# A four-layer graph network on one core: the relational products in fp32 instead of bf16 pieces

### What does this kernel compute?

```python
h = jnp.maximum(_layernorm(x, axis=-1), 0.0)
T = jnp.einsum('ne,reo->rno', embeddings, weights[l])      # 18 relations, 64 x 64 each
m0 = T[rel0, idx0] + biases[l][rel0]
m1 = T[rel1, idx1] + biases[l][rel1]
m = jnp.concatenate([m0, m1], axis=0)
d = jnp.concatenate([idx0, idx1], axis=0)
s = jax.ops.segment_sum(m, d, num_segments=N)
cnt = jax.ops.segment_sum(jnp.ones((d.shape[0],), m.dtype), d, num_segments=N)
hidden = jnp.where(cnt[:, None] > 0, s / jnp.maximum(cnt, 1.0)[:, None], 0.0)
x = x + hidden
```

### What does the change do?

`H` is turned in fp32 by one product with the fp32 identity, ACT copies 64 rows of 128 columns, and row 65 of the turned tile is ones. The weights with the bias as their row 65 are loaded in fp32 (`w_rel`), and each of the three column groups is one fp32 product. The pieces of `H`, of the weights and of the bias go, and with them GpSimd's part of the stage, the cuts on ACT and DVE, and the bf16 identity and ones. PE's loop over the tiles is written out in place of a hardware loop.

```diff
--- before.py
+++ after.py
@@ -205,7 +205,6 @@
         lane_base = sb("lane_base", [P, 1])
         lane_sign = sb("lane_sign", [P, 2 * 7])
         ident = sb("ident", [P, P])
-        ident_b = sb("ident_b", [P, P], BF16)
         ones = sb("ones", [P, P])
         upto = sb("upto", [P, P])
         strict = sb("strict", [P, P])
@@ -237,9 +236,7 @@
             step(dve.scalar_tensor_tensor(chain[:, :], length, float(TILES - 1), same[:, :], ALU.is_ge, ALU.mult))
             seen()
 
-        W, rest_w, B, rest_b = (Z[:, k * 2 * REL * F:(k + 1) * 2 * REL * F] for k in range(4))
-        b_1 = Z[:, 8 * REL * F:9 * REL * F].bitcast(BF16)
-        cut_a, cut_v, w_in = sem("cut_a"), sem("cut_v"), sem("rel_w")
+        w_in = sem("rel_w")
 
         ln_v, ln_a, ln_out = sem("ln_v"), sem("ln_a"), sem("ln_out")
         ln_steps = 12
@@ -250,9 +247,7 @@
         pool_passed, pe_passed, sp_passed, act_passed = (
             sem("pool_passed"), sem("pe_passed"), sem("sp_passed"), sem("act_passed"))
         weights = ExitStack()
-        w_00, w_11, w_20, b_parts = (weights.enter_context(nc.sbuf_tensor(n, [P, 2 * REL * F], BF16))
-                                     for n in ("w_00", "w_11", "w_20", "b_parts"))
-        ones_b = weights.enter_context(nc.sbuf_tensor("ones_b", [P, P], BF16))
+        w_rel = weights.enter_context(nc.sbuf_tensor("w_rel", [F + 1, 2 * REL * F], FP32))
         with ExitStack() as st:
             def tmp(name, shape, dt=FP32):
                 return st.enter_context(nc.sbuf_tensor(unique(name), shape, dt))
@@ -292,7 +287,6 @@
                         step(pool.affine_select(out=t[:, :], in_=t[:, :], compare_op=ALU.not_equal, fill=fill,
                                                 base=base, pattern=[[-1, P]], channel_multiplier=1))
 
-                    step(pool.memset(ones_b[:, :], 1.0))
                     for t in (ident, shift, wrap):
                         step(pool.memset(t[:, :], 0.0))
                     step(pool.memset(ones[:, :], 1.0))
@@ -360,7 +354,7 @@
                     seen()
                     step(dve.scalar_tensor_tensor(high_i, high_i, 18, code_i, ALU.logical_shift_left,
                                                   ALU.bitwise_or))
-                    dve.wait_ge(cst, 13)
+                    dve.wait_ge(cst, 12)
                     for k in range(7):
                         step(dve.tensor_scalar(bits_i[:, k:k + 1], lane_i[:, :], k, 1, ALU.arith_shift_right,
                                                ALU.bitwise_and))
@@ -373,7 +367,6 @@
                         step(dve.memset(t[:, TILES:LANE], PAD_KEY))
                     split(src_i, ia, ib)
                     step(dve.scalar_tensor_tensor(by_dst["row"][:, 0:TILES], ia, float(NT), ib, ALU.mult, ALU.add))
-                    step(dve.tensor_copy(ident_b[:, :], ident[:, :]))
 
 
             run = sem("run")
@@ -616,12 +609,7 @@
                     sp.wait_ge(dst_read, in_x // (2 * CH))
                     sp.wait_ge(dst_kept, 1)
                     sp.dma_start(X[:, :, :], x3).then_inc(ldx, 16)
-                    sp.wait_ge(keys_in, 32)
-                    sp.wait_ge(cut_v, 1)
-                    for h in range(2):
-                        sp.dma_start(W[h * F:h * F + F, :], w0[0:F, :]).then_inc(w_in, 16)
-                    for row in (0, 32, 64):
-                        sp.dma_start(B[row:row + 1, :], w0[F:F + 1, :]).then_inc(w_in, 16)
+                    sp.dma_start(w_rel[:, :], w0).then_inc(w_in, 16)
 
                 @block.gpsimd
                 def _(pool):
@@ -865,24 +853,12 @@
                             ends(by_src)
                         elif c in (8, 9):
                             spread(dve, normed, c - 8)
-                            if c == 9:
-                                dve.memset(B, 0.0).then_inc(cut_v, 1)
                         elif c in (10, 11):
                             scale(dve, normed, c - 10)
                         elif c == 12:
                             ends(by_dst)
                             for t, m in ((by_dst["same"], same_max), (by_dst["chain"], chain_max)):
                                 step(dve.tensor_scalar(m[:, :], t[:, :], 1.0, BIG, ALU.subtract, ALU.mult))
-                            dve.wait_ge(cut_a, 2)
-                            dve.tensor_tensor(rest_w, W, w_00[:, :], ALU.subtract).then_inc(cut_v, 1)
-                            dve.tensor_tensor(rest_b, B, b_parts[:, :], ALU.subtract).then_inc(cut_v, 1)
-                        elif c == 13:
-                            dve.wait_ge(cut_a, 6)
-                            dve.wait_ge(cut_v, 3)
-                            dve.tensor_tensor(w_20[0:F, :], rest_w[0:F, :], w_11[0:F, :], ALU.subtract
-                                              ).then_inc(cut_v, 1)
-                            dve.tensor_tensor(b_parts[64:65, :], rest_b[64:65, :], b_1[64:65, :], ALU.subtract
-                                              ).then_inc(cut_v, 1)
                     settle(src_sums, src_got, src_blk[:, :], out_end_i, pre_kept, NCH)
 
 
@@ -917,17 +893,6 @@
                             square(c - 6)
                         elif c in (9, 10):
                             root(c - 9)
-                        elif c == 11:
-                            act.wait_ge(w_in, 5 * 16)
-                            act.activation(w_00[:, :], W, ACT.Copy).then_inc(cut_a, 1)
-                            act.activation(b_parts[:, :], B, ACT.Copy).then_inc(cut_a, 1)
-                        elif c == 12:
-                            act.wait_ge(cut_v, 3)
-                            act.activation(w_11[:, :], rest_w, ACT.Copy).then_inc(cut_a, 1)
-                            act.activation(b_1, rest_b, ACT.Copy).then_inc(cut_a, 1)
-                            act.wait_ge(cut_a, 4)
-                            act.activation(w_20[F:P, :], w_00[F:P, :], ACT.Copy).then_inc(cut_a, 1)
-                            act.activation(b_parts[32:33, :], b_1[32:33, :], ACT.Copy).then_inc(cut_a, 1)
 
                 @block.tensor
                 def _(pe):
@@ -1101,97 +1066,48 @@
 
 
             BY_ACT = REL
-            hs_ready = sem("hs_ready")
+            unit_row = sem("rel_unit")
             hT_psum, hT_ready = sem("hT_psum"), sem("hT_ready")
             m_ready, p_dve, p_act, x_in = sem("m_ready"), sem("p_dve"), sem("p_act"), sem("rel_x")
             summed, paired = sem("rel_summed"), sem("rel_paired")
             with ExitStack() as st:
                 def tmp(name, shape, dt=FP32):
                     return st.enter_context(nc.sbuf_tensor(unique(name), shape, dt))
-                rest = tmp("rest", [P, F])
-                hp = tmp("hp", [P, 2, 3, F], BF16)
-                hT = tmp("hT", [P, 2, 2, P], BF16)
+                hT = tmp("hT", [F + 1, 2, P])
                 prod = tmp("prod", [P, 2, 2, 2 * REL, F])
                 res = tmp("res", [P, 2, 2, F])
 
-                def tiles(eng, one):
-
-                    for k in range(2):
-                        one(k, k)
-                    with eng.Fori(1, NT // 2) as i:
-                        for k in range(2):
-                            one(i * 2 + k, k)
-
-                def ahead(eng, front, back):
-
-                    front(0, 0)
-                    for k in range(2):
-                        front(k + 1, 1 - k)
-                        back(k, k)
-                    with eng.Fori(1, NT // 2 - 1) as i:
-                        for k in range(2):
-                            front(i * 2 + k + 1, 1 - k)
-                            back(i * 2 + k, k)
-                    front(NT - 1, 1)
-                    back(NT - 2, 0)
-                    back(NT - 1, 1)
-
                 with nc.Block() as block:
-                    @block.gpsimd
-                    def _(pool):
-                        def split(m, k):
-
-                            h = H[:, bass.ds(m, 1), :]
-                            h1, h0, h2 = (hp[:, k, q, :].unsqueeze(1) for q in range(3))
-                            r = rest[:, :].unsqueeze(1)
-                            wait(pool, hT_psum, m - 1)
-                            pool.sem_inc(pool_passed, 1)
-                            pool.tensor_copy(h0, h).then_inc(hs_ready, 1)
-                            pool.wait_ge(hs_ready, m * 4 + 1)
-                            pool.sem_inc(pool_passed, 1)
-                            pool.tensor_tensor(r, h, h0, ALU.subtract).then_inc(hs_ready, 1)
-                            pool.wait_ge(hs_ready, m * 4 + 2)
-                            pool.sem_inc(pool_passed, 1)
-                            pool.tensor_copy(h1, r).then_inc(hs_ready, 1)
-                            pool.wait_ge(hs_ready, m * 4 + 3)
-                            pool.tensor_tensor(h2, r, h1, ALU.subtract).then_inc(hs_ready, 1)
-                            pool.wait_ge(hs_ready, m * 4 + 4)
-                        tiles(pool, split)
-
                     @block.tensor
```

(31 more changed lines are left out.)

### Where does the old version spend its time?

The page is one execution under the profiler, slowest core; times in us unless marked ns, Lnnn a source line. Parts: engine busy times, 40 slices in busy tenths (PEclk is TensorE's granted clock), DMA queues, the critical chain, the costliest instruction groups (busy, mean ns, idle before and its releaser), DMA issues. The chain is left out here.

```text
span 7409.5 us, 108935 instructions
## 1 busy us (share of the span) xinstructions
PE 1804.3 (24%) x6924; PEld 1276.0 (17%) x6924; DVE 3015.9 (41%) x8399; ACT 699.6 (9%) x2374; POOL 5135.0 (69%) x5491
## 2 busy tenths in 40 slices
PE   0000840000000000410000000000176666666667
PEld 0000420000000000310000000000055555555554
DVE  9986764444444444542222222222333333333332
ACT  0001741111111111230000000000000000000001
POOL 5206657777777777737777777777777777777776
PEclk6555975555555555765555555555555555555555
DMA  1002013333333333312222222221122222222221
GB/s 45 10 22 63 0 40 136 131 130 132 132 129 129 132 132 132 127 47 58 55 55 55 55 55 55 55 55 52 47 71 69 69 68 68 68 68 67 70 68 45
DMA packets 398211, 554.70 MB, mean 75 GB/s; under 512 B 146901, under 2 KB 249299, under 8 KB 396214
## 3 DMA queue, kind: packets, MB, share of 16 engines
q1 hardware_dynamic: 214264, 362.95, 13.4%
q0 software_dynamic: 163968, 180.43, 10.6%
q10 hardware_dynamic: 19104, 4.02, 0.3%
HBM read 217.16 MB, written 326.61 MB: 73 GB/s over the span
## 5 line engine op out<-in xcount | busy, mean ns | idle before, releaser
L1439 POOL DMA_INDIRECT G<-htab,row_dst x1526 | 1480.7, 970 | 530.2 <-issue 421.7
L1870 POOL DMA_INDIRECT G<-htab,row_src x1526 | 1452.7, 952 | 554.3 <-issue 464.7
L2034 POOL DMA_INDIRECT G<-htab,row_dst x1526 | 1453.6, 953 | 465.3 <-issue 465.0
L1907 DVE SCALAR_TENSOR_TENSOR Wo<-Wo,gate_src,G 128x64 f32<-128x64 f32 x1526 | 434.5, 285 | 1469.4 <-DMA G<-htab,row_src 1293.8
L1489 DVE SCALAR_TENSOR_TENSOR Wo<-Wo,gate_dst,G 128x128 f32<-128x128 f32 x1526 | 530.4, 348 | 1097.8 <-DMA r<-Wo 804.3
L1309 PE MATMUL bank<-ident,Wo 128*128 128x128 f32 (+1 forms) x4 | 1.4, 414 | 3901.3 <-PEq L1431 1971.7
L2050 PE MATMUL bank<-We,attr 33*128 33x64 f32 x3136 | 770.9, 424 | 0.0
L2050 PEld LDWEIGHTS bank<-We,attr 33*128 33x128 f32 x3136 | 697.5, 325 | 210.8 <-issue 210.8
L1309 PEld LDWEIGHTS bank<-ident,Wo 128*128 128x128 f32 (+1 forms) x4 | 0.5, 166 | 3901.9 <-issue 3901.9
L2088 DVE TENSOR_SCALAR D<-bank 128x256 f32<-128x256 f32 x392 | 166.5, 425 | 1194.3 <-PE bank L2054 1085.6
L2054 PE MATMUL bank<-G,ident 128*128 128x256 f32 (+1 forms) x784 | 469.6, 702 | 538.3 <-DMA G<-htab,row_dst 538.1
(11 more groups left out here) (340 smaller groups left out, 2792.3 us busy)
## 6 DMA issues: line engine op xcount, KB each, us to landing
r<-Wo SPq DMA_DIRECT2D x392, 512.0 KB
GR<-htab ACTq DMA_DIRECT2D x9408, 0.2 KB
GR<-htab SPq DMA_DIRECT2D x6720, 0.2 KB
r<-Wo SPq DMA_DIRECT2D x784, 128.0 KB
G<-htab,row_dst POOLq DMA_INDIRECT x3052
attr<-attrT SPq DMA_DIRECT2D x392, 64.0 KB
G<-htab,row_src POOLq DMA_INDIRECT x1526
X<-x SPq DMA_DIRECT2D x1, 3136.0 KB, 11.2
```

The costliest lines, as they stand in the source:

```text
L1439: pool.indirect_dma_start(G[:, r, k, own], None, htab[0], bass.IndirectOffsetOnAxis(by_dst["row"][:, t:t + 1], 0)).then_inc(gathered[r], 16)
L1870: pool.indirect_dma_start(G[:, r, k, :], None, htab[1], bass.IndirectOffsetOnAxis(by_src["row"][:, t:t + 1], 0)).then_inc(gathered[r], 16)
L1907: dve.scalar_tensor_tensor(Wo[:, b, k, :], before_it, by_src["gate"][:, bass.ds(n * GRP + k, 1)], row, ALU.mult, ALU.add).then_inc(sum_don ...
L2034: pool.indirect_dma_start(G[:, r, k, :], None, htab[2], bass.IndirectOffsetOnAxis(by_dst["row"][:, t:t + 1], 0)).then_inc(gathered[r], 16)
```

### How long did it take before?

| | |
|---|---|
| median of 3 runs | 7406.36 us (7400.76 to 7412.87) |
| the profiled execution's own time | 7411.27 us |
| its span in the profile | 7409.5 us |
| mean granted clock of PE | 0.532 of full speed |
| busy over the span: PE, DVE, ACT, POOL (GpSimd) | 1804.3, 3015.9, 699.6, 5135.0 us |
| first and last product of the relational stage | 744.5 us and 1013.8 us of the span |

### Faster or slower?

New time over old: 1.0228, so slower.

The changed kernel takes 7575.0 us (median of 4 runs, 7570.3 to 7581.08) against 7405.0 us before (median of 4 runs): ratio 1.0228, 95% interval 1.0214 to 1.0241. It is 170 us slower, where 30 us less was forecast.

The account below looks back on a forecast made before the run. No engine was taken as full: PE's turns waited for GpSimd's splitting chain. Saving 26 us over 98 tiles plus 4 us ahead of the loop made 30 us, giving 7376 us, range 7362 to 7394, if the clock stayed full.

Parts of the forecast that it names:

- The step that failed: In the tile loop, PE's granted clock was assumed to stay full, because fp32 rows in the profile ended at short spacing.
- the short spacing: Two fp32 records of 441 columns following each other every 0.79 us, used to price 384 columns at about 0.69 us.
- the strongest way to the other side: In the loop, 65-row fp32 products not holding full clock: 4.7 us a tile, 190 us more, about 7600 us; slower 0.06.
- GpSimd's chain as the limit of the old loop: Four dependent splitting steps end late; PE's turns wait 36.0 us; removing them helps save 26 us over 98 tiles.
- PE's own work: Per tile, three fp32 products 2.07 us and a turn 0.23 us, some 2.3 us, about as much as the bf16 pieces.
- some waiting: In the loop, PE, DVE and ACT almost balanced, so waiting stays: 2.48 us a tile in place of 2.75.
- Ahead of the loop: Before the first turn, two DVE cuts of 1.35 us and a 1.6 us wait for GpSimd go: 4 us gained.

### Why was the prediction wrong?

The prediction was: GpSimd's splitting of `H` holds the loop up, fp32 products cost PE about as much as the bf16 pieces did, so a tile falls from 2.75 to 2.48 us, the path ahead of the loop loses 4 us, and the kernel takes 7376 us, if PE's clock stays full. It took 7575.0 us, 170 us more than before (ratio 1.0228, interval 1.0214 to 1.0241).

**The main cause: the fp32 products fill 65 of PE's 128 rows, and with them PE's granted clock never rises from 0.50 (1.2 GHz) in the loop.** Before, it rose to 1.00 (2.4 GHz) at 748 us, at the end of the first tile's products. PE needs 4.75 us a tile at the lower clock, is busy all the time, and the stretch from the first to the last product grows from 269.3 to 464.0 us. With the same fp32 products padded to 128 rows (zeros in the added rows of the weights) the clock went to 1.00, the stretch took 244.8 us and the kernel 7365.05 us, where the kernel before took 7426.62 us on the same chip. With the kernel before cut to 64 rows, still bf16 (which leaves the second piece of each pair and a bias piece out of the sums), the clock stayed at 0.50 in the loop and the stretch took 418.2 us, the kernel 7571.18. So in these loops, which start at 0.50, rows decide, and neither the fp32 type, nor the turn (the transposition of a tile of `H` on PE) to 64 columns, nor the written-out loop.

Point by point:

- *The step that failed* is the assumption that the clock stays full because fp32 products ended up at the short spacing in the merging of the counts. Those products filled 128 rows of PE (`128x441`), the new ones fill 65, and the prediction carried the spacing over without comparing that. In place of 2.48 us at the full clock a tile took 4.75 us at 0.50, and the loop 194.7 us more. The prediction did name the lower clock as the strongest way to the other side, at 4.7 us a tile and about 7600 us, close to what came, but gave slower only 0.06.
- *The clock was also not up to begin with.* It fell to 0.50 between the merging of the counts and the first turn, 12.82 us with PE idle, and in the kernel before too, in 14.05 us; the loop had to raise it. Had it entered at 1.00 it would have stayed: with 24 additional products of 128 rows directly ahead of the loop, the 65-row loop ran at 1.00 throughout, from 755.8 to 999.0 us, and the kernel took 7382.07 us (one run), the added products included. So "65 rows do not hold the full clock" was not what happened: they do not raise it.
- *GpSimd's chain as the limit of the old loop* was right as far as it went: at the full clock, with the chain gone, the padded kernel takes 2.49 us a tile, and the loop 24.5 us less than before; 26 us were forecast.
- *PE's own work* was a little under-sized, and a second term made up for it. At the full clock the three products take 2.13 us (2.07 forecast) and the turn 0.36 us (0.23 forecast), because from the start of a turn to the first product is longer than its columns at the rate of the merging products. PE then is busy all the time, 2.49 us, where 2.3 us of work and some waiting were assumed, so that the forecast of 2.48 us came this near is in part luck.
- *Ahead of the loop* the first product starts 5.8 us earlier in the changed kernel; 4 us were forecast.
- *Not forecast*: behind the loop 19.1 us are gained. In the three passes over the edges GpSimd's gathers have a median of 944 ns in place of 952 to 955 (944 to 947 in the four other kernels built on the changed one, 955 to 958 in the 64-row form of the kernel before). The stretch from the first gather of the first pass to the end took 6333 to 6338 us in all five kernels with the changed program, 6353 us in the kernel before and 6364 us in its 64-row form. An unused tile that puts the tiles behind it back to their old places in the padded kernel, or an unused semaphore that gives the semaphores their old numbers, left the medians at 944 and 945 ns. The cause is open, and so is whether the change has a part in it: on the chip on which these two were tried the kernel before took only 34.4 and 33.1 us more than they did (7396.22 us, one run, without a trace), and in both the first gather starts 31 us earlier than in the trace of the kernel before from another execution.

"TensorE: Matmul & The Clock Gate" of the Trainium skill, Part 1, says that the lower clock is the default and that sustained matmul activity releases it. For products of 128 rows this case agrees: the clock rose to 1.00 in the kernel before and in the padded one. For products of 65 rows the measurement differs: PE was busy through 464 us at 0.50, and the clock did not rise.

### What carries over to other kernels?

When a change alters how many of PE's rows a product fills, price it at both clocks, and look in the trace at whether PE enters the stretch at the full clock and whether anything in it has the rows that raised the clock elsewhere. A loop of products of half the rows that starts at the lower clock was freed here in two ways: by filling the rows, with zeros on the side of the weights (0.8% under the kernel before in place of 2.3% over it), and by 24 products of full rows directly ahead of it (0.6% under it, one run). A busy PE in the profile tells nothing of its clock; read the granted clock of the stretch beside it, and check it by how far apart equal products start.

### What did the runs show of the hardware?

- The clock depends on its past: the same 65-row loop ran at 0.50 for 464 us when entered at 0.50, and at 1.00 for 243 us when entered at 1.00.
- Rows count although they add nothing: the padded rows had ones on one side and zeros on the other, and the clock rose at the end of the first tile's products, at 740 us.
- At the full clock a pair of fp32 records of 384 columns takes 2.13 / 3 = 0.71 us, with 65 rows or with 128, against 0.163 us for one bf16 product of 384 columns in the kernel before (four of them between 1008.38 and 1009.03 us), 4.4 times as much. "FP8 and Floating Point Precision" of the Trainium skill, in its section TensorE Precision Notes, counts four passes through the array for true FP32; the 4.4 here is near that.
- The granted clock that a profile records is not everywhere the level at which PE ran. In the profiled execution of the 64-row bf16 kernel it reads 1.00 from the program's start to about 732 us, through these two windows of the merging of the counts as well:

```profile
722.00:724.00 2.00, 2.00 (x4) 1.00 (x3) 0.00 (x0) 0.00 (x0) 0.00 (x0) 1.00 0.00 0
726.00:728.00 2.00, 2.00 (x6) 0.76 (x5) 0.49 (x1) 0.00 (x0) 0.00 (x0) 1.00 0.00 0
```

The products in them are alike (128 rows, 441 or 432 fp32 columns, two records each), but four records fell into the first window and six into the second. By the timeline the pairs started 1.61, 1.44, 1.47 and 1.35 us apart from 719.15 us on, and 0.80 us apart from 725.02 us on. In the kernel before, where the recorded clock is 0.50 up to 724 us and 1.00 from 725 us on, the same pairs started 1.60, 1.44 and 1.11 us apart, and then 0.80 us. So PE began the merging at the lower level in both, and the 1.00 that the 64-row execution records from 719 to 724 us was not the level at which it ran. In the loop the two agree: 0.50 recorded, and 0.52 us for a bf16 product's record in place of 0.33 us.
